# Finer waits, exponentials of both slopes with a maximum, a relu kept in PSUM and v multiplied late, in a four-layer graph network on one core

### Which function is being tuned?

```python
# L0: out = relu(concat([x, (adj @ x) / max(deg, EPS)]) @ W.T)
# L1: two hypergraph convolutions out = Dn * (H @ (Be * (H.T @ (x @ W.T)))) + b
h = jax.nn.relu(hypergraph_conv(x, adj, W1, b1))
h = layer_norm(h, gamma, beta)
y = hypergraph_conv(h, adj, W2, b2)          # returned: y + x
# L2: one weight for each node, softmax over the nodes
agg = jnp.einsum('bij,bjd->bid', adj, k_m)
w = inv_scale * mask * jnp.einsum('bid,bid->bi', q, agg)
L = jax.nn.softmax(w, axis=1)[:, :, None] * v
# L3: attention on the adjacency, then two steps of diffusion
e = jax.nn.leaky_relu(sj[:, None, :] + si[:, :, None] + ab[0], negative_slope=0.2)
alpha_matrix = A * jnp.exp(e)
transition = alpha_matrix / (jnp.sum(alpha_matrix, axis=-1, keepdims=True) + 1e-12)
for k in range(Wk.shape[0]):
    H = H + Xk @ Wk[k] + bk[k]
    Xk = jnp.einsum('bij,bjd->bid', transition, Xk)
return jax.nn.relu(H)
# after each layer: x = layernorm(x + layer(x))
```

### Which lines change?

Seven things change together.

- A product runs its three terms one after the other over all k (high by high first), and can wait for the low half only ahead of the term that needs it. Several waits on both 128-row halves of a tile become waits on one half.
- Layer 2 multiplies q alone (256 columns), then the weighted sum in the bank that held the transposed input, then v (256 columns) straight before it is used; v is no longer copied to SBUF, and VectorE reads it from PSUM.
- Layer 3 takes two exponentials, one with slope 1 and one with slope 0.2, the second written back to PSUM, and VectorE takes their maximum. The exponential after the leaky slope is gone.
- The relu of layer 1 is written back to PSUM, and its square, its high half and its low half are made from there; both parts of the low half are on VectorE, none on GpSimd.
- Sums of layers 0 and 3 are kept in PSUM ahead of their relu, and the raw second weight of layer 1 has a buffer of its own.
- About a dozen VectorE operations on 128x2 become two on 128x1 each.
- All engines have a new order of stages, and stores are issued two turns later.

```diff
@@ -379,14 +379,18 @@
             def mm(out, lhs, rhs, start, stop):
                 return nc.tensor.matmul(out, lhs, rhs, start=start, stop=stop)
 
-            def product(out, lhs, rhs, k_tiles):
-
-                for k in range(k_tiles):
-                    (lh, ll), (rh, rl) = lhs(k), rhs(k)
-                    mm(out, lh, rh, k == 0, False)
-                    mm(out, lh, rl, False, False)
-                    last = mm(out, ll, rh, False, k == k_tiles - 1)
+            def product(out, lhs, rhs, k_tiles, rhs_last=False, low_ready=None):
+
+                last_terms = [(1, 0), (0, 1)] if rhs_last else [(0, 1), (1, 0)]
+                for n, (l, r) in enumerate([(0, 0)] + last_terms):
+                    if n == 2 and low_ready:
+                        low_ready()
+                    for k in range(k_tiles):
+                        last = mm(out, lhs(k)[l], rhs(k)[r], n == 0 and k == 0, n == 2 and k == k_tiles - 1)
                 return last
+
...
+
+            def l2_q(b):
 
                 first(b, c_w2)
-                ready(pe, s_x2tl, b)
                 ready(pe, s_x2th, b)
                 reuse(pe, s_x3tl, b)
-                for m, ps in enumerate((B2, A2)):
-                    last = product(ps[:, :], lambda k: (x2th[:, k, cut(m)], x2tl[:, k, cut(m)]),
-                                   lambda k: (w2h[:, k, :], w2l[:, k, :]), KF)
-                    last.then_inc(s_qvmm, 1)
+                for m in range(KN):
+                    last = product(tiles(B2)[:, m, :], lambda k: (x2th[:, k, cut(m)], x2tl[:, k, cut(m)]),
+                                   lambda k: (w2h[:, k, 0:F], w2l[:, k, 0:F]), KF,
+                                   low_ready=at_first(m, lambda: ready(pe, s_x2tl, b)))
+                last.then_inc(s_qmm, 1)
+
+            def l2_v(b):
+
+                ready(pe, s_q, b)
+                for m in range(KN):
+                    last = product(tiles(B2)[:, m, :], lambda k: (x2th[:, k, cut(m)], x2tl[:, k, cut(m)]),
+                                   lambda k: (w2h[:, k, F:2 * F], w2l[:, k, F:2 * F]), KF)
+                last.then_inc(s_v2mm, 1)
 
             def l2_agg(b):
 
                 s = b.slot(RING)
-                ready(pe, s_x2ml, b)
                 ready(pe, s_x2mh, b)
-                ready(pe, s_qv, b)
-                for m in range(KN):
-                    last = product(tiles(B2)[:, m, :], lambda k: (ath[:, s, k, cut(m)], atl[:, s, k, cut(m)]),
-                                   lambda k: (x2mh[:, k, :], x2ml[:, k, :]), KN)
+                ready(pe, s_x2tl, b)
+                for m in range(KN):
+                    last = product(tiles(A2)[:, m, :], lambda k: (ath[:, s, k, cut(m)], atl[:, s, k, cut(m)]),
+                                   lambda k: (x2mh[:, k, :], x2ml[:, k, :]), KN, True,
+                                   at_first(m, lambda: ready(pe, s_x2ml, b)))
                 last.then_inc(s_aggmm, 1)
 
...
             def l3_y01(b):
 
-                ready(pe, s_y2l, b)
-                ready(pe, s_ez, b)
+                pe.wait_ge(s_y2l, b.count(KN, KN))
+                ready(pe, s_sji, b)
                 for m, ps in enumerate((A3, B3)):
+                    if m == 1:
+                        ready(pe, s_el, b)
                     last = product(ps[:, :], lambda k: (x3th[:, k, cut(m)], x3tl[:, k, cut(m)]),
                                    lambda k: (w3h[:, k, 0:2 * F], w3l[:, k, 0:2 * F]), KF)
                     last.then_inc(s_y01mm, 1)
 
...
             stages = [
-                (l3_si_rows, 4), (l2_agg, 3), (l1_v, 2), (l2_w_rows, 3), (l3_y01, 4), (l0_y, 0), (l3_p2, 4),
-                (l1_y, 2), (l1_sx, 1), (l0_az, 0), (l3_tr, 3), (l3_p1, 4), (l1_r, 1), (l1_s, 0), (l2_tr, 2),
-                (l3_y2, 3), (l2_qv, 2), (l0_dn_rows, 0),
+                (l0_dn_rows, 1), (l1_v, 2), (l3_y01, 4), (l0_y, 0), (l3_p2, 4), (l1_y, 2), (l1_sx, 1), (l0_az, 0),
+                (l3_p1, 4), (l3_tr, 3), (l1_r, 1), (l2_tr, 2), (l1_s, 0), (l3_y2, 3), (l2_q, 2), (l2_agg, 2),
+                (l3_si_rows, 3), (l2_v, 2), (l2_w_rows, 2),
             ]
 
             steps_of(pe, stages, {l0_y: (sums_g, beta_w2), l0_az: (qk,), l0_dn_rows: (wva, bva)})
...
             def l1_r1(b):
 
-                reuse(act, s_r1l, b)
-                reuse(act, s_r1l2, b)
                 for m in range(KH):
                     if m % 2 == 0:
                         act.wait_ge(s_rmm, b.count(2, m // 2 + 1))
-                    last = nc.scalar.activation(r1[:, m, :], tiles((A1, B1)[m // 2])[:, m % 2, :], ACT.Relu,
-                                                bias=b1c[:, m:m + 1])
+                    ps = tiles((A1, B1)[m // 2])[:, m % 2, :]
+                    last = nc.scalar.activation(ps, ps, ACT.Relu, bias=b1c[:, m:m + 1])
                     if m % 2:
                         last.then_inc(s_r1, 1)
...
                     act.wait_ge(s_r1, b.count(2, m + 1))
-                    copy(r1h[:, 2 * m:2 * m + 2, :], r1[:, 2 * m:2 * m + 2, :]).then_inc(s_r1h2, 1)
+                    copy(r1h[:, 2 * m:2 * m + 2, :], tiles((A1, B1)[m])).then_inc(s_r1h2, 1)
...
-            def l3_ez(b):
+                    copy(y2h[:, m, 0:F], ps[:, 0:F]).then_inc(s_y2h, 1)
+
+            def l3_exps(b):
 
                 ready(act, s_sitr, b)
                 reuse(act, s_all, b)
                 for m in range(KN):
-                    last = copy(al[:, m, :], B3[:, 0:N], bias=sji[:, m, 0:1])
-                last.then_inc(s_ez, 1)
-
-            def l3_exp(b):
-                ready(act, s_el, b)
-                nc.scalar.activation(al[:, :, :], al[:, :, :], ACT.Exp).then_inc(s_ee, 1)
+                    nc.scalar.activation(al[:, m, :], B3[:, 0:N], ACT.Exp, bias=sji[:, m, 0:1])
+                for m, half in enumerate(SLOPE_EXPS):
+                    last = nc.scalar.activation(half, B3[:, 0:N], ACT.Exp, bias=sjs[:, m:m + 1], scale=SLOPE)
+                last.then_inc(s_ee, 1)
 
...
             stages = [
-                (l2_exp, 4), (l3_y01, 5), (l0_split_at, 1), (l0_x1, 2), (l0_z, 1), (l3_z3h, 5), (l0_split_x, 0),
-                (l2_x3, 4), (l1_sxh, 2), (l0_hbh, 1), (l0_hbl, 1), (l3_x3th, 4), (l1_x2, 3), (l1_x2mh, 3),
-                (l1_r1, 2), (l2_x2th, 3), (l1_r1h, 2), (l3_y2h, 4), (l1_sq, 2), (l2_qv, 3), (l3_ez, 4),
-                (l3_exp, 4), (l3_out, 5), (l0_dn_rows, 1), (l3_alh, 4),
+                (l0_z, 1), (l0_hbl, 1), (l3_z3h, 5), (l2_x3, 4), (l1_sxh, 2), (l0_hbh, 1), (l1_x2, 3),
+                (l3_x3th, 4), (l1_x2mh, 3), (l1_r1, 2), (l2_x2th, 3), (l1_sq, 2), (l3_y2h, 4), (l1_r1h, 2),
+                (l2_q, 3), (l0_split_x, 0), (l3_exps, 4), (l3_out, 5), (l0_dn_rows, 1), (l2_exp, 3), (l3_alh, 4),
+                (l0_split_at, 0), (l0_x1, 1), (l3_y01, 4),
             ]
 
             nc.scalar.preload_act_table_set("natural_log_exp_and_others")
...
@@ -875,8 +880,10 @@
             def shift(n, b):
 
                 ready(dve, norms[n].s_rs, b)
-                v.scalar_tensor_tensor(norms[n].shift[:, :], norms[n].mean, -1.0, norms[n].rs[:, :],
-                                       ALU.mult, ALU.mult).then_inc(norms[n].s_shift.sem, 1)
+                for m in range(KN):
+                    last = v.tensor_scalar(norms[n].shift[:, m:m + 1], norms[n].mv[:, m, 0:1], norms[n].rs[:, m:m + 1],
+                                           -1.0, ALU.mult, ALU.mult)
+                last.then_inc(norms[n].s_shift.sem, 1)
...
-            def l1_r1l(b):
-                dve.wait_ge(s_r1h2, b.count(2, 2))
-                low(r1l[:, 2:4, :], r1[:, 2:4, :], r1h[:, 2:4, :]).then_inc(s_r1l, 1)
+            def l1_r1l(half, b):
+                dve.wait_ge(s_r1h2, b.count(2, half + 1))
+                low(r1l[:, 2 * half:2 * half + 2, :], tiles((A1, B1)[half]),
+                    r1h[:, 2 * half:2 * half + 2, :]).then_inc(s_r1l, 1)
 
...
             def l2_w(b):
 
                 ready(dve, s_aggmm, b)
-                ready(dve, s_qv, b)
-                for m in range(KN):
-                    last = v.scalar_tensor_tensor(qv[:, m, 0:F], tiles(B2)[:, m, :], mask_of(b, m), qv[:, m, 0:F],
+                ready(dve, s_q, b)
+                for m in range(KN):
+                    last = v.scalar_tensor_tensor(qv[:, m, 0:F], tiles(A2)[:, m, :], mask_of(b, m), qv[:, m, 0:F],
                                                   ALU.mult, ALU.mult, accum_out=wdot[:, m:m + 1])
                 last.then_inc(s_w2, 1)
...
             def l2_t(b):
 
                 ready(dve, s_a, b)
-                for m in range(KN):
-                    last = v.scalar_tensor_tensor(t2[:, m, :], t2[:, m, :], aw[:, m:m + 1],
+                ready(dve, s_v2mm, b)
+                if b.follows(1):
+                    dve.wait_ge(s_x3, b.count(KN, 0))
+                for m in range(KN):
+                    last = v.scalar_tensor_tensor(t2[:, m, :], tiles(B2)[:, m, :], aw[:, m:m + 1],
```

(120 more changed lines are left out.)

89 lines of the change are left out of this document (42 added, 47 removed).

### What did one profiled run look like?

The page is one execution under the profiler, slowest core; times in us unless marked ns, Lnnn a source line. Parts: engine busy times, 40 slices in busy tenths (PEclk is TensorE's granted clock), DMA queues, the critical chain, the costliest instruction groups (busy, mean ns, idle before and its releaser), DMA issues.

```text
span 976.6 us, 18620 instructions
## 1 busy us (share of the span) xinstructions
PE 920.2 (94%) x5988; PEld 834.0 (85%) x5988; DVE 712.8 (73%) x2600; ACT 662.4 (68%) x1478; POOL 558.5 (57%) x677
## 2 busy tenths in 40 slices
PE   5889999999999999999999999999999999999864
PEld 4778898889989888998988899899889989988753
DVE  5467777778778777877777787787778778777652
ACT  3557777677777667777766777776667777666642
POOL 2344556665565666555566655556666555665532
PEclk9799999999999999999999999999999999999997
DMA  7101011111011111100111110011111001100000
GB/s 251 41 10 34 17 44 44 44 45 45 11 35 44 44 45 44 44 13 33 44 45 44 45 44 16 30 44 45 44 44 45 22 23 45 44 22 12 11 11 22
DMA packets 20656, 38.79 MB, mean 40 GB/s; under 512 B 2640, under 2 KB 3152, under 8 KB 20560
## 3 DMA queue, kind: packets, MB, share of 16 engines
q1 hardware_dynamic: 20560, 37.60, 11.4%
HBM read 29.21 MB, written 8.39 MB: 38 GB/s over the span
## 4 chain that ended last, share of the span: by engine, by line
PE 89%; DVE 4%; ACT 3%; issue 2%; DMA 1%; SPq 0%; POOL 0%; POOLq 0%; ACTq 0%; DVEq 0%
PE bank L380 86%; PE bank L407 3%; ACT qv L645 2%; PE bank L401 1%; DMA b_half<-in_b 1%; DVE norm_bn L865 0%; DVE y L1195 0%; ACT y L645 0%; DVE x2tl L882 0%; DVE t L1023 0%; SPq L336 0%; DVE w3l L882 0%; ACT r L740 0%; ACT w3h L645 0%; DVE sq L925 0%
## 5 line engine op out<-in xcount | busy, mean ns | idle before, releaser
L1289 POOL TENSOR_TENSOR t<-x,b_half 128x512 f32<-128x512 f32 x32 | 41.7, 1302 | 92.7 <-ACT x L645 82.8
L1249 POOL TENSOR_TENSOR norm_va<-norm_mv,eps_ln 128x2 f32<-128x2 f32 x128 | 35.4, 277 | 103.5 <-DVE norm_mv L872 101.5
L380 PE MATMUL bank<-w3h,x3th 128*128 128x258 f32 (+1 forms) x256 | 92.6, 362 | 2.1 <-DVE y L1195 1.1
L1256 POOL TENSOR_TENSOR norm_rstd<-norm_va,root 128x2 f32<-128x2 f32 x128 | 89.5, 699 | 7.8
L380 PE MATMUL bank<-w3h,x3tl 128*128 128x258 f32 (+1 forms) x256 | 87.8, 343 | 0.0
L380 PE MATMUL bank<-w3l,x3th 128*128 128x258 f32 (+1 forms) x256 | 87.5, 342 | 0.0
L645 ACT ACTIVATE z3h<-y 128x512 fp32r<-128x512 f32 x32 | 20.1, 630 | 93.8 <-DVE y L1186 93.8
L645 ACT ACTIVATE x<-t,norm_shift,norm_rstd 128x256 f32<-128x256 f32 x128 | 69.4, 592 | 9.3 <-DVE norm_shift L878 9.3
L380 PE MATMUL bank<-gh,r1h 128*128 128x258 f32 x256 | 74.0, 289 | 1.4 <-DVE r1l L882 1.4
L380 PE MATMUL bank<-sxh,w1h 128*128 128x256 f32 x256 | 72.4, 283 | 2.3 <-DVE sxl L882 2.1
L380 PE MATMUL bank<-gh,r1l 128*128 128x258 f32 x256 | 73.6, 287 | 0.0
(11 more groups left out here) (188 smaller groups left out, 3622.4 us busy)
## 6 DMA issues: line engine op xcount, KB each, us to landing
xm<-in_xm SPq DMA_DIRECT2D x32, 257.0 KB, 3.2
xt<-in_xt SPq DMA_DIRECT2D x32, 256.0 KB, 2.8
at<-in_at SPq DMA_DIRECT2D x32, 256.0 KB, 3.4
out<-xo SPq DMA_DIRECT2D x32, 256.0 KB, 2.0
w_raw<-in_w SPq DMA_DIRECT2D x1, 768.0 KB, 7.9
x<-in_w_l SPq DMA_DIRECT2D x1, 512.0 KB, 3.6
r<-in_w SPq DMA_DIRECT2D x1, 512.0 KB, 5.7
xo<-in_w SPq DMA_DIRECT2D x1, 512.0 KB, 6.2
```

The source lines that it names most:

```text
L380: return nc.tensor.matmul(out, lhs, rhs, start=start, stop=stop)
L1249: g.tensor_tensor(norms[n].va[:, :], norms[n].var, eps_ln[:, :], ALU.add).then_inc(norms[n].s_va.sem, 1)
L1256: g.tensor_tensor(norms[n].rs[:, :], norms[n].var if n == HIDDEN else norms[n].va[:, :], root[:, :], ALU.pow).then_inc(norms[n].s_rs.sem, 1)
L1289: g.tensor_tensor(t1[:, :, :], x1[:, :, :], b2_half[:, :].unsqueeze(1).to_broadcast([P, KN, F]), ALU.add).then_inc(s_x1b, 1)
```

### How long did it take before?

| | |
|---|---|
| time, median of 3 | 979.27 us (976.8 to 979.68) |
| profiled execution | 978.45 us, span 976.6 us |
| busy: PE, PEld | 920.2 us (94%), 834.0 us (85%) |
| busy: DVE, ACT, POOL | 712.8 us (73%), 662.4 us (68%), 558.5 us (57%) |
| chain that ended last | PE 89%, DVE 4%, ACT 3%, issue 2%, DMA 1% |
| PE busy from 120 to 480 us | 355.58 of 360 us, granted clock 1.00 |
| PE busy from 0 to 30 us, and from 920 us to the end | 18.9 of 30 us, and 32.1 of 56.6 us |

### What happened to the run time?

Run time went down by 2.9%.

The kernel takes 949.82 us (median of 4, 949.68 to 951.38) against 979.07 us before (median of 4); the ratio is 0.9709, with a 95% interval from 0.969 to 0.9728. The profiled execution took 949.75 us, with a span of 948.0 us against 976.6.

What follows compares the result with a forecast made beforehand. The prediction took TensorE to bound the kernel: 979.3 us less 3.5 in the steady part and 5 at the two ends of the pipeline gives 970.8, about 971 us, with a range from 959 to 981 us.

Steps and rivals of the forecast that it cites:

- gain of 3.5 us in the steady part: TensorE, steady part: 9.5 us of removed waiting, less 3.8 us and 2.2 us of added work, gains about 3.5 us.
- the two ends: Fill and drain: with the low half last, about 0.5 us a wait over about ten waits, estimated at 5 us.
- the wait's price: Weighted sum of layer 2: removing TensorE's wait for ScalarE's copy of v gains 9.5 us, in 28 waits.
- Why the copy ended last: Layer 2: TensorE waits for ScalarE's copy of v out of the bank that the weighted sum writes, 9.5 us.
- the split of q and v: Layer 2: 24 matmuls of 256 columns replace twelve of 512, adding 0.12 us a turn, 3.8 us in 32 turns.
- the restart of v behind small transposes: Product after layer 3's row-term transposes: second start 0.19 us after its first, not 0.12; adds 0.07 a turn, 2.2 us.
- The rival: Relu's second low half on VectorE makes TensorE wait 0.65 us a turn: 21 us more, 992 us; chance of slower 0.20.

### Why the direction was right and the size was not

The prediction said faster, 971 us, with 959 us as the lowest likely time; the kernel takes 949.8 us. It expected a gain of 3.5 us in the steady part, and there (26 turns of the pipeline, fourth to thirtieth graph) the change gained 18.0; at the two ends it expected 5 us, and they gained 10.8.

**The cause of the gain in the steady part.** Before, the weighted sum of layer 2 waited in each turn for ScalarE to copy both halves of q and v out of PSUM, though it writes over the first half only. With nothing changed but that wait (for the copy of the first half alone), the kernel before went from 978.7 to 961.0 us, and a turn of the pipeline from 28.42 to 27.85 us. With the products' late wait for their low halves added, again with nothing moved, it took 950.9 us, at a ratio of 0.9707 to the kernel before; the whole change is at 0.9709. So the steady part gains by removed waits of TensorE, 0.57 us a turn at the weighted sum and 0.23 us a turn at the products, nearly all of it ahead of the product of q and v and in it. The change removes the same two pauses in another way: the sum goes to another bank and starts 0.12 us after the matmul ahead of it, and the transposes of layer 2's input are moved ahead of another product, so that its low half is there in time; with the late waits inside products undone the changed kernel still has 27.69 us a turn.

**The step that failed: the wait's price.** The prediction took the worth of the removed wait, 9.5 us, from the list of waits: 28 waits of 0.34 us. That is the idle time between the end of one matmul's record and the start of the next. But a record runs on after the next matmul could have started: without the wait the sum starts 0.13 us after the transposes ahead of it, whose record lasts 0.38 us. The wait so hid 0.25 us in each turn besides the 0.34 us that it showed; by starts it cost 0.72 - 0.14 = 0.58 us a turn, about 16 us in 28 turns in place of 9.5. The Trainium skill, "Perfetto Trace Analysis", section "Tensor Engine Instruction (MATMUL, LD_WEIGHTS)", says that a matmul's end in a profile is estimated, from the instruction's size and a delay, and not observed. No run here shows when a matmul truly ends; what this trace shows is that the records overlap, as 256-column matmuls start 0.12 us apart with records of 0.28 us.

**A second pause was not seen at all.** Ahead of the product of q and v TensorE paused 0.12 us in each turn for a low half on VectorE, and the list of waits had no row for it, since the last record covered it. The steps between the starts show it: 1.66 us from the start of layer 3's first product to that of this one before, and 1.52 us with nothing changed but the late waits for low halves. (The change has 1.44 us; there layer 3's first product no longer follows small transposes, which is worth another 0.08.) The prediction put this pause at nothing and gave finer waits a worth at the two ends of the pipeline only; alone, the late waits gave 9.0 us, some 6 of them in the steady part (0.23 us in 26 turns).

**Why the copy ended last was told wrongly.** The prediction, like the description of the kernel before, had the sum wait for the bank that it writes. The copy out of that bank was done about 1.5 us before the sum started; it waited for the copy of the other half, out of a bank that it doesn't write, since one semaphore counts both. With a wait for the first half alone the sum starts 0.13 us after the transposes ahead of it.

**What it added was priced somewhat high.** The prediction put the split of q and v at 0.12 us a turn, and the restart of v behind small transposes at 0.07. Measured, the two products take 2.92 us with that restart in them, against 2.77 us for the one product where no pause stands ahead of it: 0.15 us. The other restarts moved and nearly cancel, as three more kinds of products lost 0.08 us each and three gained it. The net is 0.1 us a turn in place of 0.19: the change has 27.73 us a turn where the two finer waits alone have 27.63.

**The two ends**, the filling (first to fourth graph) and the draining (thirtieth graph to the end), gained 4.9 and 5.9 us, against an estimate of 5 for both, which the prediction explained by the late wait for the low half. About 2 us of each is the shorter turn itself (0.69 us in three turns). In the profiled runs the late waits alone gained 1.6 us in the filling and 0.9 in the draining, and with the weighted sum's wait made finer too 3.5 and 1.0. So the finer waits explain most of the filling's gain, but not that of the draining. Nor does the granted clock, which in the draining was 0.94 before and 0.92 after. What gained there, the new order or one of the parts that were not tried alone, stays open. So does what the late waits give the changed kernel: without them it took 955.1 us, but in its profiled run the clock was at 0.62 and 0.70 in two stretches of the draining where it had been at 0.87 and 0.81.

**The rival did not come.** The prediction's way to slower was a wait for the second low half of the relu, now on VectorE behind the weights of layer 2. It is ready 0.30 us before its product, and that product starts 0.14 us after the transposes ahead of it, as where nothing waits. A rival that the prediction did not name is real, though. With q and v split, the sum in the other bank and nothing else changed the kernel took 994.7 us, 1.6% longer (ratio 1.0163): the shorter product no longer covered the low half of layer 3's first product, and TensorE stood idle for 0.9 us a turn at the row terms behind it (1.06 us by starts). In the change these row terms stand behind the weighted sum, and that low half is done 0.84 us ahead of them. The exponentials of both slopes, the relu in PSUM and the split small operations were not tried one by one. Together with late v and the new order they make no difference to the whole time that was measured, as the two finer waits alone reach it; but the two kernels differ on the way, as the change takes 2.7 us more in its 26 turns and 4.9 us less in its draining.

### What carries over to other kernels?

On an engine whose records overlap, price a wait by the distance between the starts around it, set against that distance where nothing waits, and compare that for all neighbouring stages of a turn: it also finds pauses that no idle time shows. Ask of each wait that ends last whether it needs the whole of what its semaphore counts: waiting for two halves where one was needed cost 18 us here, and an edit in three places took it back. Before a product is shortened or split, look at which other engine's work it covers for the next stage.

### What did the hardware show beyond what was expected?

- A product of 256-column matmuls loses 0.08 us if it follows small transposes (its second start comes 0.20 us after its first, where 0.12 is usual). The loss moves with the order: three kinds of products had it before, four have it after.
- In the draining TensorE's granted clock fell to the lower of its two levels (1.2 GHz; a stretch at 0.62 is mostly at that level) after stretches in which TensorE was busy for 6.8 to 7.1 of 10 us, and the same products then took longer: for the last graph, the first product of layer 3 took 2.93 us in the change without late waits, at a granted clock of 0.50, and 1.75 us in the change as it is, at 1.00. The Trainium skill, "TensorE: Matmul & The Clock Gate", section "What's actually happening", has the clock follow how busy the engine has been; the granted clock here, 1.00 throughout the steady part and lower only at the two ends, agrees.
- Splitting small operations of VectorE works both ways. The shift of a norm takes 0.33 us as two of 128x1, and took 0.15 us as one of 128x2 where nothing held it. But 27 of the 128 shifts before took 0.97 to 1.28 us, and each of these ended within 0.02 us of an operation of GpSimd that ran beside it, as here in the kernel before:

```profile
496.75 1.30 POOL L1238 TENSOR_TENSOR all<-al,alh 128x512 fp32r<-128x512 f32 x1
496.79 1.27 DVE L878 SCALAR_TENSOR_TENSOR norm_shift<-norm_mv,norm_rstd 128x2 f32<-128x2 f32 x1
```

  After, no half takes more than 0.22 us, though 116 of the 256 start during an operation of GpSimd. In all the shifts took 49.2 us before and 42.0 after. The kind of operation changed with the split (SCALAR_TENSOR_TENSOR to TENSOR_SCALAR), and which of the two frees them was not tried.
